# Scan layers: skip and residual summed by TensorE and evicted by ScalarE

## What was changed

The skip: ScalarE scales U by D in place once its other readers are done (`act_scale_u`), TensorE starts the sum of each block with an identity product of the scaled U, and ScalarE copies the finished Y into DTU. The residual: TensorE adds X to the output projection with an identity product, and ScalarE copies the sum from PSUM to X. The square of the norm is taken from PSUM, in two pieces. VectorE's `dve_skip`, `dve_skip_last` and `dve_residual` are gone from the steps; D is loaded one layer ahead. Two of the three evictions of a step stand inside `act_silu_u` and `act_silu_g`.

```diff
-        def dve_skip(dve, s, i, j, m):
-            dve.wait_ge(s["y_in"], UNITS * j + QUADS * (m + 1))
-            if i == 0 and m == 0:
-                dve.wait_ge(s["d_in"], 16 * (j // 2 + 1))
-            nc.vector.scalar_tensor_tensor(
-                out=DTU[:, m, half[i]], in0=U[:, m, half[i]], scalar=DSK[:, (j // 2) % 2, m:m + 1], in1=Y[:, :],
-                op0=ALU.mult, op1=ALU.add).then_inc(s["skipped"], 1)
+        def act_scale_u(act, s, g, j, m):
+            act.wait_ge(s["dtu_ready"], IT * j + m + 1)
+            if m == 0 and j % 2 == 1:
+                act.wait_ge(s["d_in"], 16 * ((j + 1) // 2))
+            nc.scalar.activation(U[:, m, half[g]], U[:, m, half[g]], ACT.Identity,
+                                 scale=DSK[:, ((j + 1) // 2) % 2, m:m + 1]).then_inc(s["u_scaled"], 1)
+
+        def act_evict(act, s, i, j, m):
+            act.wait_ge(s["y_in"], UNITS * j + QUADS * (m + 1))
+            nc.scalar.copy(DTU[:, m, half[i]], Y[:, :]).then_inc(s["evicted"], 1)
+
+        def act_evict_last(act, s, g, j):
             if j > 0:
+                act.wait_ge(s["y_in"], UNITS * j)
+            nc.scalar.copy(DTU[:, IT - 1, half[g]], Y[:, :]).then_inc(s["evicted"], 1)
 
         def pool_gate(pool, s, h, m, turn):
-            pool.wait_ge(s["skipped"], turn)
+            pool.wait_ge(s["evicted"], turn)
...
-        def pe_out_last(pe, s, g, j):
+        def pe_out_last(pe, s, g, j, residual=True):
             pe.wait_ge(s["gated"], IT * j + 1)
             for o in range(KC):
                 nc.tensor.matmul(R[o][0:KP, :], wout[:, IT - 1, o * KP:(o + 1) * KP], DTU[:, IT - 1, half[g]],
+                                 start=False, stop=not residual).then_inc(s["out_in"], 1)
+            for o in range(KC if residual else 0):
+                nc.tensor.matmul(R[o][0:KP, :], c["ident"][0:KP, 0:KP], X[:, o, half[g]], start=False, stop=True
+                                 ).then_inc(s["x_sum"], 1)
+
+        def act_residual(act, s, g, j, o):
+            act.wait_ge(s["x_sum"], KC * j + o + 1)
+            nc.scalar.copy(X[:, o, half[g]], R[o][0:KP, :]).then_inc(s["x_added"], 1)
...
         def act_square(act, s, g, j, entering=False):
-            if not entering:
-                act.wait_ge(s["x_added"], KC * (j + 1))
             if j > 0:
                 act.wait_ge(s["proj_in"], 2 * IT * j)
-            nc.scalar.activation(HT, X[:, :, half[g]], ACT.Square).then_inc(s["squared"], 1)
+            for o in range(KC):
+                if not entering:
+                    act.wait_ge(s["x_sum"], KC * j + o + 1)
+                src = X[:, o, half[g]] if entering else R[o][0:KP, :]
+                nc.scalar.activation(HT[:, o, :], src, ACT.Square).then_inc(s["squared"], 1)
...
-        def act_silu_u(act, s, g, j):
+        def act_silu_u(act, s, g, j, entering=False):
             act.wait_ge(s["u_sum"], (IT - 1) * (j + 1))
             nc.scalar.activation(U[:, 0:IT - 1, half[g]], U[:, 0:IT - 1, half[g]], ACT.Silu).then_inc(s["u_ready"], 1)
+            if not entering:
+                act_evict(act, s, 1 - g, j, 0)
...
             for m in range(IT):
                 act.wait_ge(s["proj_in"], 2 * IT * j + IT + m + 1)
                 nc.scalar.activation(G[:, m, half[g]], R[m % 2][:, :], ACT.Silu).then_inc(s["g_ready"], 1)
+                if m == 1 and not entering:
+                    act_evict(act, s, 1 - g, j, 1)
...
             def accumulate(j, u):
                 v = UNITS * j + u
+                if u % QUADS == 0:
+                    m = u // QUADS
+                    pe.wait_ge(s["evicted"], IT * j + m + 1)
+                    if j > 0:
+                        pe.wait_ge(s["u_scaled"], IT * (j - 1) + m + 1)
+                    nc.tensor.matmul(Y[:, :], c["ident"][:, :], U[:, m, half[j % 2]], start=True, stop=False)
                 if u < UNITS - 1:
                     pe.wait_ge(s["hc_done"], v + 1)
-                if u % QUADS == 0:
-                    pe.wait_ge(s["skipped"], IT * j + u // QUADS + 1)
...
                 decays(j, 3)
+                act_evict_last(act, s, g, j)
                 if i == 0:
                     act.wait_ge(s["a_loaded"], 16 * (j // 2 + 1))
                     act_a(act, s, (j // 2 + 1) % 2)
+                act_residual(act, s, g, j, 0)
                 act_square(act, s, g, j)
+                act_residual(act, s, g, j, 1)
                 decays(j, 4)
...
                 decays(j, 6)
+                if j > 0:
+                    act_scale_u(act, s, i, j - 1, IT - 1)
                 act_convolved(act, s, g, j, 0, 0)
...
                 decays(j, 11)
+                act_scale_u(act, s, g, j, 0)
                 if j + 1 < steps:
                     spread_dtu(j + 1, 0)
                     decays(j + 1, 0)
+                act_scale_u(act, s, g, j, 1)
+                if j + 1 < steps:
                     decays(j + 1, 1)
...
-                    if u == 1:
-                        dve_skip_last(dve, s, g, j)
-                    elif u == QUADS + 2:
-                        dve_skip(dve, s, i, j, 0)
-                    elif u == 2 * QUADS + 1:
-                        dve_skip(dve, s, i, j, 1)
...
-                    if u == 1:
-                        dve_residual(dve, s, g, j, X)
-                    elif u == 2:
+                    if u == 2:
                         dve_norm(dve, s, g, j)
```

More of the change, by code:

```diff
@@ L310, in _ @@
                 nc.vector.memset(DTU[:, :, half[1]], 0.0).then_inc(s["zeroed"], 1)
-                nc.vector.memset(DSK[:, 1, :], 0.0).then_inc(s["zeroed"], 1)
             @block.tensor
             def _(pe):
-                pe.wait_ge(s["zeroed"], 4)
+                pe.wait_ge(s["zeroed"], 3)
                 nc.tensor.matmul(Y[:, :], c["ident"][:, :], DTU[:, 0, half[1]], start=True, stop=True
@@ L320, in mamba @@
                       (WDT[:, :], d["m_dt"][last]), (A_LOG[:, :], d["m_alog"][last]), (FW[:, :], d["m_final"]),
+                      (DSK[:, 0, :], d["m_d"][last]),
                       (DG[:, :, :].rearrange("p k m -> p (k m)"), d["m_diag"][last])])
-        def dve_skip(dve, s, i, j, m):
-            dve.wait_ge(s["y_in"], UNITS * j + QUADS * (m + 1))
-            if i == 0 and m == 0:
-                dve.wait_ge(s["d_in"], 16 * (j // 2 + 1))
-            nc.vector.scalar_tensor_tensor(
-                out=DTU[:, m, half[i]], in0=U[:, m, half[i]], scalar=DSK[:, (j // 2) % 2, m:m + 1], in1=Y[:, :],
-                op0=ALU.mult, op1=ALU.add).then_inc(s["skipped"], 1)
-        def dve_skip_last(dve, s, g, j):
-            if j > 0:
[L335 to L339, removed]
+        def act_scale_u(act, s, g, j, m):
[8 more added lines that the diff above has]
+        def act_evict_last(act, s, g, j):
+            if j > 0:
+                act.wait_ge(s["y_in"], UNITS * j)
+            nc.scalar.copy(DTU[:, IT - 1, half[g]], Y[:, :]).then_inc(s["evicted"], 1)
         def pool_gate(pool, s, h, m, turn):
-            pool.wait_ge(s["skipped"], turn)
+            pool.wait_ge(s["evicted"], turn)
             nc.gpsimd.tensor_tensor(DTU[:, m, half[h]], DTU[:, m, half[h]], G[:, m, half[h]], ALU.mult
@@ L360, in pe_out_last, with pe_square_sum @@
                 nc.tensor.matmul(R[o][0:KP, :], wout[:, IT - 1, o * KP:(o + 1) * KP], DTU[:, IT - 1, half[g]],
[L361 to L367, removed]
+                                 start=False, stop=not residual).then_inc(s["out_in"], 1)
[5 more added lines that the diff above has]
+            nc.scalar.copy(X[:, o, half[g]], R[o][0:KP, :]).then_inc(s["x_added"], 1)
         def act_square(act, s, g, j, entering=False):
-            if not entering:
-                act.wait_ge(s["x_added"], KC * (j + 1))
             if j > 0:
                 act.wait_ge(s["proj_in"], 2 * IT * j)
-            nc.scalar.activation(HT, X[:, :, half[g]], ACT.Square).then_inc(s["squared"], 1)
-        def pe_square_sum(pe, s, j):
-            pe.wait_ge(s["squared"], j + 1)
+            for o in range(KC):
[3 more added lines that the diff above has]
+                nc.scalar.activation(HT[:, o, :], src, ACT.Square).then_inc(s["squared"], 1)
+        def pe_square_sum(pe, s, j, entering=False):
+            pe.wait_ge(s["squared"], KC * (j + 1))
+            if not entering:
+                pe.wait_ge(s["x_added"], KC * j + 1)
             for k in range(KC):
@@ L395, in act_rstd, with dve_norm @@
             nc.scalar.activation(RSTD, RSTD, ACT.Identity, scale=NEWTON).then_inc(s["rstd_scaled"], 1)
-        def dve_norm(dve, s, g, j):
+        def dve_norm(dve, s, g, j, entering=False):
             dve.wait_ge(s["rstd_squared"], j + 1)
+            if not entering:
+                dve.wait_ge(s["x_added"], KC * (j + 1))
             nc.vector.scalar_tensor_tensor(out=R[1][0:KP, :], in0=R[0][0:KP, :], scalar=DIM * 1e-5,
@@ L424, in act_projected @@
             act.wait_ge(s["proj_in"], 2 * IT * j + m + 1)
-            if m == 0 and not entering:
```

(30 more changed lines are left out.)

## The program it belongs to

```python
def step(h, inp):
    u_t, dt_t, B_t, C_t = inp
    dA = jnp.exp(dt_t[:, :, None] * A)
    h = dA * h + (dt_t * u_t)[:, :, None] * B_t[:, None, :]
    y = jnp.einsum('bin,bn->bi', h, C_t)
    return (h, y)
...
return jnp.moveaxis(ys, 0, 1) + u * Dp          # the skip
...
h = rmsnorm(x, nw)
xz = jnp.einsum('blh,ch->blc', h, in_w)
u, z = jnp.split(xz, 2, axis=-1)
u = jax.nn.silu(causal_conv(u, cw, cb))
...
y = selective_scan(u, dt, A, Bm, Cm, dp)
y = y * jax.nn.silu(z)                          # the gate
```

## Where the time went without the edit

| | |
|---|---|
| time, median of 3 (lowest to highest) | 5445.69 us (5443.51 to 5459.6) |
| the profiled execution: its time, its span | 5460.56 us, 5458.8 us |
| busy over the span: PE, DVE, ACT, POOL | 78%, 69%, 47%, 49% |
| the scans (DVE), 384 of 4418 ns | 1696.7 us |
| DB (DVE), 384 of 2298 ns | 882.2 us |
| one step, from first scan to first scan | 1499.4 to 1589.3 us |

### Its profile

How to read it: one execution, slowest core, us unless ns; L and a number is a source line. 1 busy time by engine, 2 the same in 40 slices (tenths; PEclk the granted TensorE clock), 3 DMA queues, 4 the chain that set the end, 5 groups by cost and what they waited for, 6 DMA issues and landing times. The chain is left out here.

```text
span 5458.8 us, 38512 instructions
## 1 busy us (share of the span) xinstructions
PE 4234.4 (78%) x11737; PEld 2076.5 (38%) x11737; DVE 3774.2 (69%) x2865; ACT 2539.4 (47%) x4349; POOL 2694.2 (49%) x1278
## 2 busy tenths in 40 slices
PE   2598988888888889898989888686985111699795
PEld 1133333333333333333333334562544000378452
DVE  0299999999999999999999735003314899422263
ACT  0476667676767676666667524112021222211242
POOL 4288788887888888888887700110000333111000
PEclk9899999999999999999999979787575555799896
DMA  2223232322323132313232200330010000135100
GB/s 52 85 83 131 87 117 98 115 109 94 115 98 136 69 135 77 138 71 133 83 131 81 96 9 1 97 96 17 0 53 9 0 0 0 36 89 143 38 1 9
DMA packets 94857, 399.92 MB, mean 73 GB/s; under 512 B 18259, under 2 KB 42980, under 8 KB 59164
## 3 DMA queue, kind: packets, MB, share of 16 engines
q1 hardware_dynamic: 85508, 381.15, 20.0%
q0 software_dynamic: 6464, 9.68, 0.6%
q10 hardware_dynamic: 2680, 6.62, 0.5%
HBM read 378.63 MB, written 18.77 MB: 73 GB/s over the span
## 5 line engine op out<-in xcount | busy, mean ns | idle before, releaser
L832 POOL TENSOR_TENSOR H<-H,CR 128x2048 f32<-128x2048 f32 x352 | 1591.9, 4530 | 352.1 <-DVE H L892 351.8
L892 DVE TENSOR_TENSOR_SCAN H<-DA,DB 128x2048 f32<-128x2048 f32 x384 | 1696.7, 4418 | 82.1 <-PE Y L715 74.0
L715 PE MATMUL Y<-H,ident 128*128 128x512 f32 x3072 | 1455.7, 625 | 100.7 <-POOL H L832 100.7
L767 ACT ACTIVATE DA<-DT,A 128x512 f32<-128x512 f32 x1536 | 974.6, 710 | 148.3 <-DVE H L892 147.1
L715 PEld LDWEIGHTS Y<-H,ident 128*128 128x128 f32 x3072 | 608.3, 202 | 945.0 <-issue 783.6
L879 DVE TENSOR_TENSOR DB<-DTUP,BR 128x2048 f32<-128x2048 f32 x384 | 882.2, 2298 | 83.6 <-ACT DTUP L775 62.2
L419 PE MATMUL R<-FO,WIN 96*128 96x512 f32 x792 | 371.4, 605 | 37.8 <-ACT G L467 32.8
L436 PE MATMUL R<-U,DG 128*128 128x508 f32 (+3 forms) x792 | 356.7, 593 | 8.1 <-ACT U L427 8.1
L2605 PE MATMUL T<-ident_b,PR 128*128 128x128 bf16 x192 | 29.0, 307 | 355.1 <-DVE PR L2738 355.1
L1475 PE MATMUL R<-XF,WU 96*128 96x256 f32 x1080 | 241.5, 383 | 3.2 <-ACT XF L1539 1.8
L419 PEld LDWEIGHTS R<-FO,WIN 96*128 96x128 f32 x792 | 149.6, 192 | 244.0 <-issue 176.7
(11 more groups left out here) (495 smaller groups left out, 6403.5 us busy)
## 6 DMA issues: line engine op xcount, KB each, us to landing
BR<-bc_rows SPq DMA_DIRECT2D x130, 1024.0 KB, 7.0
CR<-bc_rows SPq DMA_DIRECT2D x130, 1024.0 KB, 5.9
WU<-s_up SPq DMA_DIRECT2D x17, 1152.0 KB, 9.2
DG<-m_diag SPq DMA_DIRECT2D x17, 768.0 KB, 4.3
WIN<-m_in SPq DMA_DIRECT2D x17, 576.8 KB, 4.8
WD<-s_down SPq DMA_DIRECT2D x17, 576.0 KB, 4.0
WD<-a_w SPq DMA_DIRECT2D x15, 579.0 KB, 3.8
WU<-a_w SPq DMA_DIRECT2D x15, 576.0 KB, 5.5
```

The source lines that it names most:

```text
L715: ins = nc.tensor.matmul(Y[:, :], c["ident"][:, :], H[:, v % RING, r, :], start=(n == 0), stop=(n == STATE - 1))
L767: nc.scalar.activation(DA[:, v % RING, r, :], DT[:, m, half[j % 2]], ACT.Exp, scale=A[:, t % 2, at:at + 1]).then_inc(s["da_ready"], 1)
L832: nc.gpsimd.tensor_tensor(H[:, v % RING, :, :], H[:, v % RING, :, :], CR[:, q, :, :], ALU.mult).then_inc(s["hc_done"], 1)
L892: nc.vector.tensor_tensor_scan(H[:, v % RING, :, :].rearrange("p r t -> p (r t)"), DA[:, v % RING, :, :].rearrange("p r t -> p (r t)"), DB ...
```

## Timing with the edit

Slower: a run takes 2.0% more time than it did.

The changed kernel takes 5558.88 us (median of 4, 5553.67 to 5564.53) against 5446.89 us for the kernel before in the same runs: a ratio of 1.0201, 95% interval 1.018 to 1.0222. It is 112 us slower.

A forecast was written before the change was run, and what follows sets the result against it. A step was taken as a ring through all engines, closed by GpSimd in its second half. Gate 4.5 us later, first half 1.7 us cost against 2 us returned: net about 4 us a step, 125 us, giving 5570 us (5490 to 5630).

The forecast's parts named there:

- VectorE is nearly full and is freed of 3.6 us a step: VectorE, scan layers: busy 86.97 of 89.90 us; three skips (742 ns) and two residual additions (666 ns) go, 3.6 us a step.
- The gate of block 1 starts 4.5 us later: GpSimd, second half: the gate waits for ScalarE's eviction behind the second silu of G, ending near 1572.0; 4.5 us later.
- Nothing behind it on GpSimd has slack: GpSimd after the gate: unit 8's product, dt work and unit 9 follow without pause, so unit 9 comes 4.5 us later.
- The first half of the step is about even: Residual through PE and ScalarE takes about VectorE's time; two more PE products cost 1.7 us, a higher clock returns 2 us.
- Net about 4 us a step, 125 us: Whole step: the gate's delay set against the first half, about 4 us a step slower, 125 us in all, 2.3%.
- The strongest way to the other side: ScalarE reaches G's silu some 5 us earlier, gate unwaiting, half of 3.6 us kept: 5390 us; faster by over 0.3%: 0.09.

The follow-up runs named there:

- the kernel with the early eviction: Changed kernel with ScalarE's copy of block 1's Y moved ahead of the last steps of the log for dt; 5438.53 us, ratio 0.9977 to the kernel before.

## Looking back

### Why the prediction was right

The main cause of the 112 us is one wait on GpSimd. The gate of block 1 (the product of that block's Y with G) used to follow a skip done on VectorE and waited for nothing. Now it follows a 0.59 us copy on ScalarE that stands behind the log of dt, a table load and two silus of G, and GpSimd idles 4.48 us for it in each of 32 steps (a step is one half of the tokens in one layer). Two runs show it from both sides. With that copy moved ahead of the log, and nothing else, the changed kernel took 5438.5 us, 0.23% under the kernel before. And the kernel before, given only that wait, took 5566.6 us, 2.1% over.

The steps of the prediction, one by one:

- VectorE is nearly full and is freed of 3.6 us a step: right in kind, too large in size. That figure was a sum of single durations (742 and 666 ns). They overlap their neighbours in the trace: a skip starts before the product ahead of it has ended. VectorE's busy time over 31 steps fell from 2667.26 to 2580.62 us, 2.8 us a step. Little hung on it.
- The gate of block 1 starts 4.5 us later: right, 4.48 us on average, forecast from the time of the second silu plus one copy.
- Nothing behind it on GpSimd has slack: right. From the start of unit 7's product to the end of unit 11's, GpSimd took 34.73 us in the step before (1557.53 to 1592.26) and 39.25 us after (1606.89 to 1646.14), 4.52 us more.
- The first half of the step is about even, since two products more cost 1.7 us and a higher clock gives back 2: right in the sum (the rest of the step, without the waits on GpSimd, moved by 0.09 us), while each of the two was worth less to the step than forecast. The kernel before with three products more on TensorE took 5486.9 us, 38 us over, 1.0 us a step by its trace. Against it, from the first of the sums of squares to the end of units 0 and 1 TensorE took 10.53 us before (1513.61 to 1524.14) and 9.69 us after (1562.73 to 1572.42) with one product of 0.86 us more in it, so 1.7 us came back on TensorE. But with the residual alone put back on VectorE the time was 5585.9 us, 27 us or 0.8 us a step more than in the changed kernel. That both came out smaller by about as much is luck.
- Net about 4 us a step, 125 us: near, and a little too large. The terms themselves (4.5 and 1.7 less 2) add up to 4.2 us, or 134 us; the step grew by 3.43 us, 110 us over 32 steps. The term that was left out is GpSimd's wait before the last block's gate, at the start of a step, which shrank by 0.96 us. TensorE has less of a backlog there: before, it summed units 9 to 11 in one piece of 11.97 us from 1583.16; after, it had caught up and waited 0.80 us for GpSimd ahead of unit 10, so the last sum comes out sooner after GpSimd's product:

```profile
1641.56 7.13 PE L731 MATMUL Y<-H,ident 128*128 128x512 f32 x16 [0.80 <-POOL H L856]
```

  The kernel before with the forced wait shows the same, 3.42 for 4.22 us.
- The strongest way to the other side, that ScalarE would reach the silu about 5 us sooner and half of the relief be kept: it did not. From the start of the last block's gate to unit 7's product took 50.49 us after (1556.40 to 1606.89) and 50.48 before (1596.00 to 1646.48). ScalarE's chain to the silu starts from TensorE's dt product there, and that did not move.

Where did VectorE's 2.8 us a step go, some 90 us in all? Even without the wait only 10 us were left of them. What follows is read from the traces, and no run tests it by itself. In the kernel with the early eviction VectorE is busy 2582.5 of 2758.2 us, 94%, and the step is set by a ring that passes through it only in part. GpSimd works from unit 7 to unit 11 without a pause, 34.74 us; then come the last sum and copy, the gate, the output projection, the norm, and the scans up to unit 7, the last of which waits 2.57 us for TensorE where it waited 1.18 before:

```profile
1553.03 4.42 DVE L892 TENSOR_TENSOR_SCAN H<-DA,DB 128x2048 f32<-128x2048 f32 x1 [1.18 <-PE Y L715]
```

With the early eviction:

```profile
1546.74 4.42 DVE L909 TENSOR_TENSOR_SCAN H<-DA,DB 128x2048 f32<-128x2048 f32 x1 [2.57 <-PE Y L729]
```

From the start of the last block's gate to the norm on VectorE the ring got shorter, 10.58 us (1590.06 to 1600.64) for 12.00 (1507.05 to 1519.05). From the norm to the scan of unit 7 it got longer, 34.86 us (1511.88 to 1546.74) for 33.98 (1519.05 to 1553.03), although a skip is gone there: two of the added products went into a stretch in which TensorE was busy for 36.38 of 36.60 us (1516.40 to 1553.00 before). The skip of block 1 lay beside GpSimd's unbroken stretch, in which VectorE did not end last. That leaves 0.5 us a step.

The Trainium skill, page "Perfetto Trace Analysis", section "Identifying the Most-Contended Engine", advises to optimize the engine with the highest occupancy first. Here that was VectorE, 2667.26 of 2776.0 us over 31 steps, or 96%; relieving it moved the time by -0.23% at best and by +2.0% as the change had it. The Trainium skill, same page, section "Optimization Strategy", says to look for the gaps on that engine and what blocks it. The trace agrees: the gaps on VectorE ahead of the scans grew from 82.1 to 235.1 us, and all but 21 us of them name TensorE, whose own gaps ahead of its sums name GpSimd (166.5 of 166.7 us).

### What to carry to other kernels

When work moves to another engine, its place in that engine's queue counts for more than its length: ask what stands ahead of it there and who waits for it. A copy of 0.59 us made GpSimd wait 4.48 us a step by standing behind the log of dt, a table load and two silus, and 4.0 us a step came back when it was moved ahead of them. Before an engine that is 96% busy is relieved, follow one step around all engines; here another engine worked without a pause through more than a third of it, and by the traces relief beside that stretch did not count. And a product added to TensorE is not paid by its length alone: three of 0.86 us cost 1.0 us a step together in the kernel before, and where two filled a gap the clock stayed at 1.00, for 0.62 without them.

### What the runs showed of the hardware

TensorE's clock answered to a few products more or less. In the step before, TensorE was idle 3.29 us ahead of the sum of squares, and the granted clock from 1513.60 to 1516.70 was 0.62, the mean of a stretch that lies partly at 1.2 and partly at 2.4 GHz (the row of the sum of squares, then that of the window, with the clock third from the end):

```profile
1513.61 3.04 PE L381 MATMUL R<-FO,ones 96*96 96x512 f32 x4 [3.29 <-ACT FO L376]
...
1513.60:1516.70 3.10, 3.09 (x5) 1.27 (x6) 3.06 (x2) 2.42 (x5) 3.10 (x1) 0.62 0.00 0
```

With the residual's products in that gap the idle time was 1.34 us and the clock stayed at 1.00:

```profile
1562.73 1.96 PE L387 MATMUL R<-FO,ones 96*96 96x512 f32 x4 [1.34 <-ACT FO L380]
...
1562.70:1564.70 2.00, 1.97 (x5) 0.93 (x6) 2.00 (x1) 2.00 (x4) 2.00 (x1) 1.00 0.04 8
```

These four records, the sum of squares, took 3.04 us where the mean clock was 0.62 and 1.96 us where it was 1.00. The Trainium skill, page "TensorE: Matmul & The Clock Gate", section "What's actually happening", says that "the default state is throttled, and activity releases the throttle"; the trace agrees. The other direction came as a surprise: with the three skip products taken out of the kernel with the early eviction, the clock was 0.55 at the last output projection, after a wait of 2.02 us, and 1.00 in the kernel that has them, after a wait of 2.17 us. Without them:

```profile
1582.50:1586.10 3.60, 3.56 (x5) 1.38 (x6) 3.50 (x2) 0.00 (x0) 3.60 (x1) 0.55 0.37 155
```

With them:

```profile
1591.30:1595.10 3.80, 3.68 (x8) 1.22 (x8) 3.70 (x2) 0.87 (x2) 3.80 (x2) 1.00 0.13 54
```

The wait just ahead was no longer than in the other kernel, so it alone does not tell the clock that follows. The kernel with the early eviction has a place at the lower clock too: behind a wait of 2.46 us for the silu of G, the clock from 1565.90 to 1570.00 was 0.50, and four records of the input projection took 3.78 us, where the kernel before took 1.98 us behind a wait of 1.03:

```profile
1566.16 3.78 PE L427 MATMUL R<-FO,WIN 96*128 96x512 f32 x4 [2.46 <-ACT G L475]
```

On average over the steps the records of the last output projection took 913 ns without the skip's products and 672 ns with them. What exactly lowered the clock was not tried.
